# Setup work spread over the first batch, and the tail of an attention phase reordered

### Which function is being tuned?

```python
mod = (silu(c) @ wmod).reshape(32, 6, 1, 256)          # sa, ca, ga, sb, cb, gb
ga = (2 * (ga >= 0) - 1) * maximum(abs(ga), 0.25)      # gb likewise
h = layernorm(x) * (1 + ca) + sa
x = x + ga * attn(h, Wqkv, Wout)       # causal softmax with ALiBi slopes, then @ Wout
h = layernorm(x) * (1 + cb) + sb
x = x + gb * ffn(h, ln1_g, ln1_b, w1, b1, ln2_g, ln2_b, w2, b2)

def ternary_quant(w):                                  # applied to w1 and w2
    scale = 1.0 / clip(mean(abs(w)), 1e-05)
    return clip(round(w * scale), -1.0, 1.0) / scale

def ffn(x):
    h = layer_norm(x, ln1_g, ln1_b)
    h = gelu(h @ ternary_quant(w1).T + b1)
    h = layer_norm(h, ln2_g, ln2_b)
    return h @ ternary_quant(w2).T + b2
```

### What does the change do?

Start: VectorE makes one of the four ternary parts in iteration -1 (at split 2) and the other three in batch 0 (splits 0, 2 and 3), in the order 2, 3, 0, 1, and the modulation rows in split 1 of batch 0. Each part is now computed in place in `raw[i]`, with `attn[1]` as scratch, where it had used `k_st[1]` and `q_st[1]`. The stores on GpSimd and the waits on them move accordingly.

End: the last gated output weights (batch 31) are made on GpSimd in split 1 of iteration 32, where they had been made in iteration 33. The statistics of the third prepared batch (`statistics_h(2)`, `mean_and_variance_h(2)`) move on VectorE from split 2 to the end of split 3 of iteration 32, and its normalisation from the units 0 to 3 to the unit 9 of split 0 in iteration 33. The exact scores of batch 31's last two groups take turns in four banks (`ex_bank[0]`, `ex_bank[1]`, `mx_bank[0]`, `mx_bank[1]`), where they had taken turns in two.

```diff
--- before.py
+++ after.py
@@ -202,8 +202,8 @@
     over = attn[1][:, :, :].rearrange("p t c -> p (t c)")
     under = probs[0][:, 6:8, :].rearrange("p u n -> p (u n)")
     rounded = attn_hi_all[:, :], attn_lo_all[:, :]
-    above, below = (k_st[1][:, 2 * i:2 * i + 2, :].rearrange("p a n -> p (a n)") for i in range(2))
-    ternary = [q_st[1][:, 2 * i:2 * i + 2, :].rearrange("p a n -> p (a n)") for i in range(4)]
+    above = over
+    TERNARY = (2, 3, 0, 1)
     ones = v_ones[1][:, 0, 0:4, :].rearrange("p h d -> p (h d)")
     col_ps = mx_bank[0][:, 0:4 * NB].rearrange("p (j b) -> p j b", j=4)
     row_ps = [a[0:NB, :] for a in (pv_bank, ex_bank[0], ex_bank[1])]
@@ -211,6 +211,20 @@
 
     def mx_of(b, s, u):
         return mx_bank[unit_of(b, s, u) % MX_BANKS]
+
+    def alone(n, g):
+
+        return n == NB - 1 and g >= 2
+
+    def turn_of(g, u):
+
+        return UNITS * (g - 2) + u
+
+    def ex_of(n, g, u):
+
+        if alone(n, g):
+            return (ex_bank[0], ex_bank[1], mx_bank[0], mx_bank[1])[turn_of(g, u) % 4]
+        return ex_bank[u % 2]
 
     def h_t(q, k):
 
@@ -258,11 +272,9 @@
             def body(b, hb, par):
                 if isinstance(b, int) and b == -1:
                     additive_rows(sp, 0)
-                if b == 0:
+                if b == 1:
 
                     sp.wait_ge(tern_out, 16 * 4)
-                if b == 1:
-
                     sp.wait_ge(setup_out, 16)
                 if there(b + 2) and not (isinstance(b, int) and b == -2):
 
@@ -326,6 +338,23 @@
                 ins = pool.memset(v_ones[i][:, :, :, :], 1.0)
             ins.then_inc(ones_ok, 1)
 
+            def gated_weights(n):
+
+                q, half = n % 2, n // 2
+                wait(pool, gate_in[q], 16 * (half + 1))
+                wait(pool, wo_ps, 2 * n)
+                if n == 0:
+                    pool.wait_ge(w_out_in, 16)
+                for k in range(KC):
+
+                    wait(pool, gated_ok, KC * n + k)
+                    pool.tensor_tensor(w_gated[:, :], w_out[:, k, :], gate[q][:, :], ALU.mult).then_inc(product_ok, 1)
+                    pool.tensor_tensor(w_gated_hi[:, k, :], w_out[:, k, :], gate[q][:, :], ALU.mult).then_inc(ghi_ok, 1)
+                    pool.wait_ge(product_ok, KC * n + k + 1)
+                    pool.wait_ge(ghi_ok, KC * n + k + 1)
+                    pool.tensor_tensor(w_gated_lo[:, k, :], w_gated[:, :], w_gated_hi[:, k, :].bitcast(F32),
+                                       ALU.subtract).then_inc(gated_ok, 1)
+
             def inverse_std(n):
 
                 pool.wait_ge(aggr_ok, n + 1)
@@ -356,26 +385,8 @@
                 pool.tensor_tensor(h_rstd[:, :], h_var_eps[:, :], half_pow[:, :], ALU.pow).then_inc(h_rstd_ok, 1)
 
             def body(b, hb, par):
-                if isinstance(b, int) and b == 0:
-
-                    pool.wait_ge(rows_ok, 1)
-                    pool.dma_start(mod_rows, rows).then_inc(setup_out, 16)
-                n = b - 2
-                if there(n):
-
-                    wait(pool, gate_in[par], 16 * hb)
-                    wait(pool, wo_ps, 2 * n)
-                    if isinstance(n, int) and n == 0:
-                        pool.wait_ge(w_out_in, 16)
-                    for k in range(KC):
-
-                        wait(pool, gated_ok, KC * n + k)
-                        pool.tensor_tensor(w_gated[:, :], w_out[:, k, :], gate[par][:, :], ALU.mult).then_inc(product_ok, 1)
-                        pool.tensor_tensor(w_gated_hi[:, k, :], w_out[:, k, :], gate[par][:, :], ALU.mult).then_inc(ghi_ok, 1)
-                        pool.wait_ge(product_ok, KC * n + k + 1)
-                        pool.wait_ge(ghi_ok, KC * n + k + 1)
-                        pool.tensor_tensor(w_gated_lo[:, k, :], w_gated[:, :], w_gated_hi[:, k, :].bitcast(F32),
-                                           ALU.subtract).then_inc(gated_ok, 1)
+                if there(b - 2) and b <= NB:
+                    gated_weights(b - 2)
                 for s in range(4):
                     m, mg = MAXT[s]
                     if there(b + m):
@@ -392,18 +403,21 @@
                             wait(pool, v_ps, 2 * (b + 1))
                             pool.tensor_tensor(tiles_of(h_lo[k]), h_t((par + 1) % 2, k), tiles_of(h_hi[k]).bitcast(F32),
                                                ALU.subtract).then_inc(hlo_ok, 1)
-                    if s in (1, 2) and b == -1:
-                        for i in (2 * s - 2, 2 * s - 1):
-                            pool.wait_ge(tern_ok, i + 1)
-                            pool.dma_start(io["tern"][:, 1024 * i:1024 * i + 1024],
-                                           ternary[i].bitcast(F32)).then_inc(tern_out, 16)
                     if s == 0 and b == 0:
-                        pool.wait_ge(tern_out, 16 * 4)
                         additive_rows(pool, 1)
+                    for turn in {(-1, 2): (0,), (0, 0): (1,), (0, 2): (2,), (0, 3): (3,)}.get((b, s), ()):
+                        i = TERNARY[turn]
+                        pool.wait_ge(tern_ok, turn + 1)
+                        pool.dma_start(io["tern"][:, 1024 * i:1024 * i + 1024], raw[i]).then_inc(tern_out, 16)
+                    if (b, s) == (0, 1):
+                        pool.wait_ge(rows_ok, 1)
+                        pool.dma_start(mod_rows, rows).then_inc(setup_out, 16)
                     if (b, s) == (NB, 0):
                         inverse_std(NB + 2)
                     if s == 0 and b + 1 in (NB, NB + 1):
                         scale_and_shift(b + 1 - NB)
+                    if (b, s) == (NB, 1):
+                        gated_weights(NB - 1)
                     if s == 1 and b + 1 in (NB, NB + 1):
                         inverse_std_h(b + 1 - NB)
                     if (b, s) == (NB, 1):
@@ -486,10 +500,9 @@
                         for i in range(3):
                             ins = act.activation(rows[:, 512 * i:512 * i + 512], row_ps[i], ACT.Copy)
                         ins.then_inc(rows_in_ok, 1)
-                    if isinstance(b, int) and b == 0 and s == 2:
-
+                    if (b, s) == (0, 3):
+                        act.wait_ge(tern_out, 16 * 2)
                         act.wait_ge(setup_out, 16)
-                        act.wait_ge(tern_ok, 4)
                     e, g = EXACT[s]
                     n = b + e
                     v, vg = VALUE[s]
@@ -499,7 +512,7 @@
                             if u == 0:
 
                                 wait(act, pv_ps, GROUPS * n + g - 1)
-                            act.activation(probs[g % 2][:, u, :], ex_bank[u % 2][:, :], ACT.Exp).then_inc(exp_ok, 1)
+                            act.activation(probs[g % 2][:, u, :], ex_of(n, g, u)[:, :], ACT.Exp).then_inc(exp_ok, 1)
                         if s == 0 and u < NT and loaded(b + 1):
                             normalise_x(b + 1, (par + 1) % 2, u)
                         if (b, s) == (NB, 1) and 2 <= u < 2 + NT:
@@ -582,14 +595,14 @@
                 link(dve.reciprocal(scale[:, :], clipped[:, :]))
                 link(dve.reciprocal(keep["inv_scale"][:, :], scale[:, :]))
 
-            def ternary_weights(*parts):
-
-                for i in parts:
-                    w = i // 2
-                    wait(dve, tern_ok, i)
-                    link(dve.tensor_scalar(above, raw[i], scale[:, w:w + 1], 0.5, ALU.mult, ALU.is_gt))
-                    link(dve.tensor_scalar(below, raw[i], scale[:, w:w + 1], -0.5, ALU.mult, ALU.is_lt))
-                    dve.tensor_tensor(ternary[i], above.bitcast(F32), below.bitcast(F32), ALU.subtract).then_inc(tern_ok, 1)
+            def ternary_weights(turn):
+
+                i = TERNARY[turn]
+                w = i // 2
+                wait(dve, tern_ok, turn)
+                link(dve.tensor_scalar(above, raw[i], scale[:, w:w + 1], 0.5, ALU.mult, ALU.is_gt))
+                link(dve.tensor_scalar(raw[i], raw[i], scale[:, w:w + 1], -0.5, ALU.mult, ALU.is_lt))
+                dve.tensor_tensor(raw[i], above, raw[i], ALU.subtract).then_inc(tern_ok, 1)
 
             def statistics(n, half, q, t):
                 tile = x[q] if n < NB + 2 else ahead[2]
@@ -720,18 +733,22 @@
                         if (b, s, u) == (NB, 1, 9):
                             for t in range(NT):
                                 normalise_h(1, t)
-                        if (b, s) == (NB, 2) and 2 <= u < 2 + NT:
-                            statistics_h(2, u - 2)
-                        if (b, s, u) == (NB, 2, 7):
+                        if (b, s, u) == (NB, 3, 9):
+                            for t in range(NT):
+                                statistics_h(2, t)
                             mean_and_variance_h(2)
-                        if (b, s) == (NB + 1, 0) and u < NT:
-                            normalise_h(2, u)
+                        if (b, s, u) == (NB + 1, 0, 9):
+                            for t in range(NT):
+                                normalise_h(2, t)
```

(20 more changed lines are left out.)

### What does the profiler show before the change?

One profiled execution on the slowest core, in us unless ns is written; L12 is line 12 of the kernel. 1 busy time (PEld: TensorE's weight loads), 2 busy tenths in 40 slices (PEclk: granted clock), 3 DMA queues, 4 the chain that ended last, 5 costly groups with the idle time before them and its releaser, 6 DMA issues. The chain is left out here.

```text
span 2372.5 us, 59840 instructions
## 1 busy us (share of the span) xinstructions
PE 2266.3 (96%) x23622; PEld 1650.8 (70%) x23622; DVE 1699.1 (72%) x4080; ACT 1632.6 (69%) x2958; POOL 867.1 (37%) x1025
## 2 busy tenths in 40 slices
PE   4999999999999999999999999997899999999997
PEld 2566666666666666666666666654799999999996
DVE  5677777777777777777777777775677777777764
ACT  3566676666766676666766667664788888888873
POOL 2222232222322232222322222224466666666643
PEclk8799999999999999999999999998999999999999
DMA  6223322234223332233222332232233333333221
GB/s 241 92 75 111 127 97 84 98 105 132 84 84 111 108 116 84 84 111 130 95 84 103 105 127 84 84 116 95 72 97 101 91 90 92 96 101 91 69 61 47
DMA packets 184251, 235.93 MB, mean 99 GB/s; under 512 B 19843, under 2 KB 127875, under 8 KB 183845
## 3 DMA queue, kind: packets, MB, share of 16 engines
q1 hardware_dynamic: 174772, 227.64, 29.2%
q0 software_dynamic: 9200, 4.47, 0.8%
HBM read 92.33 MB, written 35.85 MB: 54 GB/s over the span
## 5 line engine op out<-in xcount | busy, mean ns | idle before, releaser
L502 ACT ACTIVATE probs<-ex_bank 128x512 f32<-128x512 f32 x1280 | 701.3, 595 | 354.8 <-PE ex_bank L820 351.1
L792 PE MATMUL mx_bank<-k_st,q_st 63*128 63x256 f32 (+2 forms) x2048 | 587.7, 374 | 15.9 <-DVE row_max L656 13.9
L807 PE MATMUL ex_bank<-q_st,k_st 64*128 64x256 f32 (+2 forms) x2048 | 579.0, 371 | 16.3 <-ACT probs L502 15.7
L792 PEld LDWEIGHTS mx_bank<-k_st,q_st 63*128 63x128 f32 x2048 | 309.4, 188 | 180.4 <-issue 58.0
L386 POOL DMA_DIRECT2D q_st<-neg_max x256 | 141.5, 556 | 724.3 <-PE ex_bank L820 630.3
L656 DVE TENSOR_REDUCE row_max<-mx_bank 128x1 f32<-128x512 f32 x512 | 331.2, 683 | 81.0 <-PE mx_bank L820 79.5
L807 PEld LDWEIGHTS ex_bank<-q_st,k_st 64*128 64x128 f32 x2048 | 300.3, 186 | 43.0 <-ACT probs L502 36.5
L913 PE MATMUL pv_bank<-probs,v_ones 128*32 128x512 f32 (+3 forms) x4096 | 328.5, 439 | 0.3 <-ACT probs L502 0.3
L1318 DVE SCALAR_TENSOR_TENSOR f_ulo<-ut_ps,gain,f_uhi 128x512 fp32r<-128x512 f32 x256 | 192.3, 751 | 187.8 <-ACT f_uhi L1183 187.6
L659 DVE TENSOR_REDUCE row_max<-mx_bank 128x1 f32<-128x384 f32 x512 | 280.3, 547 | 0.0
L820 PE MATMUL mx_bank<-masks 64*128 64x64 bf16 (+1 forms) x3584 | 278.5, 197 | 0.0
(11 more groups left out here) (181 smaller groups left out, 4952.6 us busy)
## 6 DMA issues: line engine op xcount, KB each, us to landing
q_st<-dense_q_hi SPq DMA_DIRECT2D x128, 256.0 KB, 2.5
k_st<-dense_k_hi SPq DMA_DIRECT2D x128, 256.0 KB, 3.2
x<-in_x SPq DMA_DIRECT2D x32, 512.0 KB, 5.5
q_st<-dense_q_lo SPq DMA_DIRECT2D x64, 256.0 KB, 2.5
k_st<-dense_k_lo SPq DMA_DIRECT2D x64, 256.0 KB, 3.3
res<-in_x SPq DMA_DIRECT2D x32, 512.0 KB, 4.3
x_rows<-res SPq DMA_DIRECT2D x32, 512.0 KB, 4.4
x<-x_rows SPq DMA_DIRECT2D x24, 512.0 KB, 3.8
```

Source lines behind the costliest of these rows:

```text
L502: act.activation(probs[g % 2][:, u, :], ex_bank[u % 2][:, :], ACT.Exp).then_inc(exp_ok, 1)
L792: pe.matmul(bank[:, at:at + keys], q_st[q][rows, pair, P * block_:P * block_ + P], k_st[q][rows, pair, 0:keys], start=(half == 0), stop=False)
L807: pe.matmul(bank[:, at:at + T - first], k_st[q][rows, pair, P * keys:P * keys + P], q_st[q][rows, pair, first:T], start=(half == 0), stop= ...
```

### What were the times without the change?

| | |
|---|---|
| time before, median of 3 runs | 2368.46 us (2367.97 to 2369.81) |
| the profiled execution's own time | 2374.28 us |
| its span in the profile | 2372.5 us |
| TensorE busy | 2266.3 us (96%) |
| VectorE busy | 1699.1 us (72%) |
| ScalarE busy | 1632.6 us (69%) |
| GpSimd busy | 867.1 us (37%) |
| mean granted TensorE clock | 0.986 |

### What happened to the run time?

The kernel needs nearly the same time, 0.17% more.

| | before | changed |
|---|---|---|
| median of 20 runs each | 2370.43 us | 2374.06 us |
| lowest to highest | 2367.80 to 2372.83 | 2372.56 to 2376.08 |
| ratio to before, 95% interval | | 1.0017, 1.001 to 1.0023 |
| profiled execution, own time (span) | 2374.28 (2372.5) | 2373.07 (2371.3) |

What follows compares the result with a forecast made beforehand. VectorE was taken to set the pace at the start. From 2368.46 us, -12 us at the start and -0.5 us at the end, where three effects nearly cancel, gave 2356 us, range 2349 to 2363.

Steps and rivals of the forecast that it cites:

- The start's term: Batch 0's first splits: first maximum 13 us sooner, 2.5 us charged for new waits, 1.5 us credited for clock; -12 us.
- 13 us won at the first row maximum: At the start, one part and the statistics stand ahead of the first maximum, so it comes near 42.7 instead of 55.68.
- 2.5 for new waits: Batch 0: three parts and the modulation rows move in, mostly hidden by VectorE's room and behind TensorE; 2.5 us charged.
- The end's term: Attention's last two splits: three effects nearly cancel, together -0.5 us.
- The credit for the clock: Start: 1.5 us credited for stretches that may now run at clock 1.00, where batch 0 was granted 0.50.
- three effects that nearly cancel: End of attention: four banks, weights made sooner and the third batch's later normalisation, together -0.5 us.
- the four banks: End of attention: four banks can recover part of the 1.5 us that TensorE idles in each 10.
- the 5.5 us normalisation: End, VectorE: the weights' operations delay GpSimd's inverse deviation, so this 5.53 us normalisation starts about 3 us later.
- the 3.60 us wait for the weights: End of attention: making the gated weights sooner removes this 3.60 us wait.
- The 1 us for the third batch's normalisation: End of attention: the third batch's normalisation now follows the last residual add, about +1 us.
- The strongest way to be slower: Spread VectorE work keeps TensorE half idle, clock low into full splits: +18 against -13, 2373 us; slower 0.03.

### Why was the prediction wrong?

**Main cause of the outcome.** The kernel became slower, and not only less fast than forecast, by GpSimd's drain, the time that GpSimd takes to finish where the attention phase ends and all engines wait for each other. The new start changes the five setup stores that GpSimd issues itself (when, among which other transfers, and from which tiles), and the drain grows from 1.2 us to 11.3 us. The edits to the end move GpSimd's last operation (the third batch's inverse deviation) to 1641 us, so that this drain ends 3.3 us behind TensorE's and holds all engines. Three results show it: with the third batch back at its old place the drain is as long but ends 2.4 us ahead of TensorE, and that kernel took 2371.0 us, where the changed kernel with one tiny operation more on GpSimd, and the drain in the way, took 2374.0 us beside it; with the end edits alone the drain is 1.5 us and the time that of before (ratio 0.9997); with the five setup stores issued by SyncE the drain is 1.5 us and the ratio falls from 1.0000 to 0.9978.

**The steps that failed** are two terms of the forecast's sum, -12 us for the start and -0.5 us for the end. The start's term was mis-sized: of 13 us won at the first row maximum it gave back 2.5 for new waits, where 11 of 14 us were given back. By the traces 3.0 us are left (1.8 us by the times of the kernel with the start part alone). The end's term had no drain in it at all: by the traces the end takes 4.2 us more. Together that is 13.7 of the 16.1 us between the forecast's -12.5 and the measured +3.6; the larger part of it is the start's.

**What stands beside the drain's 3.3 us.** From the last transposed row maxima of attention to the fifth rounding of h in the feed-forward phase it takes 80.2 to 81.2 us in the four kernels with the new end and the drain in the way, and 74.7 and 74.8 us in the two with the new end and a short drain. For the two kernels that differ in who issues the five stores alone (80.26 and 74.76 us), 0.9 us of the 5.5 stand before TensorE's drain, 3.1 are the longer wait at the border and 1.5 stand behind it. The parts before and behind go with the clock: it is at 0.50 from 1629.0 to 1656.3 us in the one, and from 1629.7 to 1640.0 us in the other. In the first it was low before TensorE reached the border at 1646.7 us, which a drain that holds TensorE only from there on doesn't explain; that this part is the drain's is not shown. TensorE: Matmul & The Clock Gate in the Trainium skill (Part 1) says that the throttled state is the default and activity releases it; the traces agree in that the changed kernel's TensorE was busy 3.7 of the 10 us from 1630, at 0.50, and 9 tenths or more of every slice behind 1660 us but the last, where the clock's row shows 9 throughout.

**The start: step right, size wrong.** The forecast said that the first maximum comes 13 us sooner; it did, 41.97 against 55.68. It then charged 2.5 us for new waits and credited 1.5 us for the clock, a sum of -12. The first split of batch 1 ends with the fifth transposed maxima; the five kernels with the new start and GpSimd's order as in the change reach them at 112.7 us on average, the three with the old start at 115.7: 3.0 us are left. Beside the kernel with the end edits alone (first maximum at 56.02), the 14.05 us are given back split by split, by the distances of the transposed maxima: 2.50 us to the first (TensorE waits 1.66 us for batch 1's normalisation, which had been ready in the long stall, and VectorE makes a part), 1.41 us in the split with the modulation rows, 3.50 us in the next one, 1.09 and 2.48 us after it: 10.98 in all.

The 3.50 us are the clock: it came back at 79 to 80 us in both kernels, so the changed one ran 10 us more of its work at half rate. In all seven kernels with the new start this split is longer than the 11.13 us of the one with the end edits alone, by 0.36 to 0.41 us for each us of it at half clock. The credit for the clock had the wrong sign in the changed kernel's trace: 37.5 us at 0.50 before 112 us, against 34.2 with the end edits alone. It isn't so in each trace: with the inverse deviation put first, as below, there were 27.3 us.

The 2.48 us are a chain that the forecast did not follow: GpSimd waits 8.09 us for the last ternary part with the inverse deviation of batch 2 behind it, ScalarE waits for that deviation, TensorE 1.44 us for ScalarE, and the clock falls for 3.4 us at 100.6 us. With the deviation put first that distance was 11.13 us instead of 13.61, the clock did not fall, and the ratio was 1.0000 instead of 1.0017. With the stores given to SyncE as well it was 12.45 us, with the clock down for 3.4 us at 97.1 us, so that the order on GpSimd is not the only thing that can bring this fall.

**The end.** The forecast had three effects that nearly cancel, and counted from the last transposed maxima to TensorE's drain they do: TensorE's last products with the values begin 1.3 us sooner (18.55 against 19.83 us; the four banks), the 5.5 us normalisation starts 2.2 us later (3 forecast), the 3.60 us wait for the weights is gone, and TensorE drains 0.55 us later (0.20 us sooner in the kernel with the end edits alone). The 1 us for the third batch's normalisation behind the last residual add did not come: it took 1.38 us and ended at 1647.9, ahead of TensorE's drain at 1648.7.

**The strongest way to be slower** was named as a clock that stays low through the full splits, +18 us, 2373 us in all. That the time is near is luck: the clock was back at 80 us and fell again for 3.4 us at 100.6 us, and the split that it slowed lost 3.5 us by it.

**What the profiles don't sum to.** 3.0 us gained at the start and 4.2 us lost at the end (81.15 against 76.65 and 77.22) give about +1 us, and the runs say +3.6 us (2.4 to 5.5 by the interval). The profile of before, slow at its start, makes a part of the gap: without it the old starts stand at 114.8 us, the gain is 2.1 us and the sum +2. The kernel before spreads over 5 us, the changed one over 3.5, and the profiles differ from each other just where the clock falls and rises. How often it stays high there in the timed executions was not measured.

**What stays open** is why five transfers in the first 100 us make a drain 1540 us later longer by 9.80 us. It is not their number: GpSimd's queue carries 9200 packets in the kernel before and in the changed one. A power as last operation, the dropped wait for the stores and the loading of code are ruled out. The stores' order, the transfers between them and the tiles that they read changed together; which of these it is was not tried.

### What carries over to other kernels?

Where a border makes all engines meet, look at every engine's drain, also at that of an engine with hardly any work: here GpSimd was 37% busy and set when the next phase began. Before crediting a removed stall in full, follow the next splits: work that had been ready during the stall becomes a new wait, and what is pulled ahead into a stretch at half clock runs at half rate. On an engine that runs in program order, put the short link of a chain ahead of a wait for something that nobody needs soon.

### What did the runs show of the hardware that had not been expected?

GpSimd's drain at the border was 1.18 to 1.50 us in four traces and 10.98 to 11.34 us in six, with nothing between, by whether GpSimd issued five stores in the new order; TensorE's and SyncE's were 0.007 to 0.008 us in all. VectorE: DVE Perf Modes in the Trainium skill (The DRAIN you can't avoid) gives the drains of the preamble and postamble around a kernel as constant, about 12 ns, on all five engines. The drains here stand between two phases of the kernel; TensorE's and SyncE's are of that order of size, and GpSimd's are a hundred times as long and more.

Four normalisations of 128x256 on VectorE took 5.50 us beside two scaling operations of 2.35 us on GpSimd, and the same four took 1.38 us with GpSimd idle. SBUF — State Buffer in the Trainium skill (A bandwidth-pool intuition that's wrong) says that of GpSimd and a VectorE operation that takes both ports one fully blocks the other; the difference of 4.1 us, nearly the 4.7 us of GpSimd's two operations, agrees. So do the single records: the first two normalisations took 2.43 and 2.50 us, and each ended 0.15 us behind one of GpSimd's two operations; the other two, with GpSimd idle, took 0.40 us each.
